# Router logits from fp16 halves, a first image pair in two row parts, and a new order of steps

### What is the reference?

```python
out = conv3x3(binarize(x), binarize(w1))
out = jnp.clip(batchnorm_train(out, gamma1, beta1), -1.0, 1.0)
out = conv3x3(binarize(out), binarize(w2)) + x
x = jnp.clip(batchnorm_train(out, gamma2, beta2), -1.0, 1.0)
t = _to_tokens(x)
t = t + _L1_attn_ref(_ln_t(t), Wt, Wx, bh, Wa, ba)     # tanh scores in a band of 32, softmax
...
logits = tokens.astype(jnp.float32) @ router_w.astype(jnp.float32).T
probs = jax.nn.softmax(logits, axis=-1)
rw, re = jax.lax.top_k(probs, TOP_K)
...
h = jax.nn.gelu(tokens @ w1[e] + b1[e], approximate=False)
y = h @ w2[e] + b2[e]
out = out + combine[:, e:e + 1] * y
```

### What was edited?

The first pair of images is loaded, binarised and packed in two row parts, rows 0 to 14 and the rest; the first convolution starts on its first half with the top part. Ten more warm-up matmuls follow the transposes of the weights. The router's logits come from the fp16 halves of x2 and of the router weights, which GpSimd splits once; a new VectorE step adds the two column groups of logits. The fp32 copy of x2 is gone. The last sum and store are made in two parts. The list ORDER is new as a whole.

```diff
+START_WARM = 10
+PARTS_OF_LAST = ((0, HALF // 2), (HALF // 2, HALF))
+TOP = (SIDE // 2 + 1) * SIDE
...
+                if g == 0:
+                    sp.dma_start(xres[:, 0:2, 0:TOP], x_d[:, 0:2, 0:TOP]).then_inc(s_xtop, 16)
+                    sp.dma_start(xres[:, 0:2, TOP:], x_d[:, 0:2, TOP:]).then_inc(s_x[g], 16)
...
-                sp.wait_ge(s_fin, n + 1)
-                sp.dma_start(out_d[:, j, b * HALF:(b + 1) * HALF], half_of(j, b)).then_inc(s_store, 16)
+                for k, (t0, t1) in enumerate(PARTS_OF_LAST if n == CHAINS - 1 else ((0, HALF),)):
+                    sp.wait_ge(s_fin, n + 1 + k)
+                    sp.dma_start(out_d[:, j, b * HALF + t0:b * HALF + t1], half_of(j, b)[:, t0:t1]).then_inc(s_store, 16)
...
+                if name == "router_halves":
+                    pool.wait_ge(s_cwok, 3)
+                    link(g_.tensor_scalar(rws[:, :], rwT[:, 0, :], W_SCALE, None, ALU.mult))
+                    link(g_.tensor_copy(rwhl[:, 0, :], rws[:, :]))
+                    g_.tensor_tensor(rwhl[:, 1, :], rws[:, :], rwhl[:, 0, :], ALU.subtract).then_inc(s_rw, 1)
...
-                if name == "keep_x2":
-                    act.wait_ge(s_x2b, n + 1)
-                    if n > 1:
-                        act.wait_ge(s_res, n - 1)
-                        act.wait_ge(s_logit, n - 1)
-                    a_.activation(x2T[:, n % 2, :], second[:, 0:HALF], ACT.Copy).then_inc(s_x2T, 1)
...
-            for g in range(2):
-                sign_pair(g)
-                pack(0, g)
+            for rows_, ready in (((0, TOP), s_xtop), ((TOP, T), s_x[0])):
+                dve.wait_ge(ready, 16)
+                t0, t1 = rows_
+                v_.tensor_scalar(bits[:, 0, t0:t1], xres[:, 0, t0:t1], 0.0, CENTRE, ALU.is_ge, ALU.subtract)
...
+            sign_pair(1)
+            pack(0, 1)
...
+                if name == "logit_sum":
+                    dve.wait_ge(s_logit, n + 1)
+                    make((name, n), v_.tensor_reduce(logits, logits_of(n).rearrange("p i h e -> p i e h"), AX_X, ALU.add))
...
             turn_weights(0, psW)
+            warm_up(START_WARM, psX[:, 0, :], squares[:, 0:P], squares)
             pe.wait_ge(s_cwok, 1)
...
                 if name == "logits":
-                    pe.wait_ge(s_x2T, n + 1)
+                    pe.wait_ge(s_split, n + 1)
+                    if n == 0:
+                        pe.wait_ge(s_rw, 1)
+                    high, low = xhl[:, n % 2, 0:HALF], xhl[:, n % 2, HALF:]
                     for i in range(LT):
-                        ins = mm(logits_of(n)[:, i * EXPERTS:(i + 1) * EXPERTS], x2T[:, n % 2, TOK * i:TOK * (i + 1)],
-                                 rwT[:, 0, :],
-                                 start=True, stop=True)
+                        at_ = slice(TOK * i, TOK * (i + 1))
+                        mm(logits_of(n)[:, i], high[:, at_], rwhl[:, :, :], start=True, stop=False, skip_group_check=True)
+                        ins = mm(logits_of(n)[:, i, 0], low[:, at_], rwhl[:, 0, :], start=False, stop=True,
+                                 skip_group_check=True)
```

More of the change, by code:

```diff
@@ L119 @@
[L119 to L148, removed]
@@ L154 @@
[L154 to L163, removed]
@@ L169 @@
-    2, weigh 4 3, weigh 4 4, gelu 5 2, low_x2 1 2, down 4 1, down 4 2, high_t1 1 3, logits 1 2, weigh_values 1
-    3, residual 1 2, weigh 4 5, down 4 3, top 1 2, up 5 2, gate 1 2, up 5 3, top_index 1 2, gelu 5 3, gelu 5 4,
-    add_values 1 3, square_t1 1 3, weigh 4 6, down 4 4, down 4 5, down 4 6, chosen 1 2, high_product 5 1,
-    copy_weights 1 2, down 4 7, low_product 4 4, up 5 4, gelu 5 5, low_product 4 6, turn_t1 1 3, weigh 4 7, gelu
-    5 6, weigh 5 0, gap 1 2, keep_weights 1 2, up 5 5, up 5 6, gelu 5 7, high_product 5 4, gelu 6 0, down 5 0,
@@ L174 @@
-    low_t1 1 3, down 5 1, turn_weights 1 2, up 5 7, up 6 0, down 5 2, widen 1 3, tilt 1 2, weigh 5 1, down 5 3,
-    up 6 1, turn_x2 1 3, gelu 6 1, weigh 5 2, weights 1 2, round_weights 1 2, finish 4 0, t1_sum 1 3, up 6 2, up
-    6 3, logits 1 3, low_product 5 1, rest_weights 1 2, t1_var 1 3, weigh 5 3, weigh 5 4, weigh 5 5, down 5 4,
-    down 5 5, down 5 6, t1_normalise 1 3, weigh 5 6, weigh 5 7, low_product 5 4, low_product 5 6, keep_x2 1 3,
-    top 1 3, gap 1 3, top_index 1 3, chosen 1 3, up 6 4, up 6 5, turn_weights 1 3, tilt 1 3, weights 1 3, down 5
@@ L184 @@
-    up 7 5, up 7 6, high_product 6 4, gelu 7 1, weigh 6 7, weigh 7 0, weigh 7 1, t1_rstd 1 3, gelu 7 2,
-    high_product 6 6, finish 6 0, gelu 7 3, gelu 7 4, low_product 7 1, high_product 7 1, gelu 7 5, down 7 0,
-    gelu 7 6, weigh 7 2, weigh 7 3, down 7 1, down 7 2, weigh 7 4, weigh 7 5, high_product 7 4, weigh 7 6,
-    high_product 7 6, up 7 7, low_product 7 4, low_product 7 6, down 7 3, down 7 4, down 7 5, down 7 6, gelu 7
-    7, weigh 7 7, down 7 7, finish 7 0
+    scale_w1 0 0, window_rstd 0 0, window_rstd 0 1, turn_windows 0 0, batch_norm 0 0, scale_w2 0 0, clip 0 0,
@@ new lines @@
+    window_rstd 0 2, clip 0 1, batch_norm 0 1, batch_norm 0 2, batch_norm 0 3, clip 0 2, clip 0 3, turn_windows
+    0 1, turn_windows 0 2, window_sum 0 0, window_sum 0 1, turn_windows 0 3, window_var 0 0, window_var 0 1,
+    window_sum 0 2, window_sum 0 3, high_w1 0 0, window_var 0 2, window_var 0 3, normalise 0 0, normalise 0 1,
+    normalise 0 2, clip 1 0, normalise 0 3, clip 1 1, clip 1 2, clip 1 3, square_windows 0 0, square_windows 0
+    1, scale_queries 0 0, window_rstd 0 3, scale_keys 0 0, add 0 0, queries 0 0, add 0 1, add 0 2, add 0 3,
@@ new lines @@
+    low_w1 0 0, add 0 4, keys 0 0, spread_rstd 0 0, turn_windows 1 0, turn_windows 1 1, square_windows 0 2,
+    window_sum 1 0, add 0 5, square_windows 0 3, batch_norm 1 0, batch_norm 1 1, batch_norm 1 2, batch_norm 1 3,
+    add 0 6, window_sum 1 1, add 0 7, window_var 1 0, window_rstd 1 0, window_var 1 1, window_sum 1 2,
+    window_sum 1 3, window_rstd 1 1, keep_rstd 0 0, window_var 1 2, turn_windows 1 2, turn_windows 1 3,
+    window_rstd 1 2, score 0 0, normalise 1 0, normalise 1 1, window_var 1 3, normalise 1 2, band 0 0, band 0 1,
@@ new lines @@
+    queries 1 0, band_max 0 0, window_rstd 1 3, band_max 0 1, put_queries 0 0, subtract_max 0 0, subtract_max 0
+    1, score 0 1, square_windows 1 0, square_windows 1 1, score 0 2, score 0 3, keep_warm 0 0, square_windows 1
+    2, band 0 2, score 0 4, score 0 5, sum 0 0, band_max 0 2, score 0 6, score 0 7, widen 0 0, inverse 0 0,
+    turn_scores 0 0, low_w2 0 0, subtract_max 0 2, divide 0 0, scale_queries 1 0, scale_keys 1 0, tanh 0 0, tanh
+    0 1, tanh 0 2, sum 0 1, add 1 0, keys 1 0, spread_rstd 1 0, add 1 1, turn_probs 0 0, band 0 3, add_values 0
@@ new lines @@
+    0, keep_warm 0 1, weigh_values 0 0, tanh 0 3, band_max 0 3, tanh 0 4, add 1 2, add 1 3, add 1 4, score 1 0,
+    tanh 0 5, turn_t1 0 0, square_windows 1 3, score 1 1, router_halves 0 0, tanh 0 6, tanh 0 7, inverse 0 1,
+    high_w2 0 0, keep_scores 0 0, score 1 2, t1_sum 0 0, add 1 5, score 1 3, score 1 4, score 1 5, normalise 1
+    3, t1_var 0 0, divide 0 1, add 1 6, t1_normalise 0 0, add 1 7, turn_x2 0 0, low_x2 0 0, exp 0 0, exp 0 1,
+    turn_probs 0 1, keep_rstd 1 0, put_queries 1 0, score 1 6, keep_probs 0 0, exp 0 2, residual 0 0, tanh 1 0,
@@ new lines @@
+    tanh 1 1, logits 0 0, logit_sum 0 0, t1_rstd 0 0, tanh 1 2, square_t1 0 0, subtract_max 0 3, tanh 1 3, up 0
+    0, top 0 0, tanh 1 4, weigh_values 0 1, gap 0 0, sum 0 2, tanh 1 5, tanh 1 6, high_x2 0 0, top_index 0 0,
+    add_values 0 1, score 1 7, keep_probs 0 1, chosen 0 0, inverse 0 2, tilt 0 0, turn_t1 0 1, weights 0 0, sum
+    0 3, round_weights 0 0, rest_weights 0 0, inverse 0 3, divide 0 2, divide 0 3, turn_weights 0 0, t1_sum 0 1,
+    up 0 1, up 0 2, t1_var 0 1, tanh 1 7, exp 0 3, band 1 0, gate 0 0, t1_normalise 0 1, band_max 1 0,
@@ new lines @@
+    turn_scores 1 0, up 0 3, subtract_max 1 0, gelu 0 0, low_x2 0 1, copy_weights 0 0, turn_probs 0 2, turn_x2 0
+    1, widen 0 1, widen 0 2, residual 0 1, logit_sum 0 1, up 0 4, up 0 5, top 0 1, gap 0 1, top_index 0 1,
+    t1_rstd 0 1, add_values 0 2, chosen 0 1, keep_scores 1 0, tilt 0 1, weights 0 1, square_t1 0 1, low_t1 0 2,
+    round_weights 0 1, logits 0 1, weigh_values 0 2, weigh 0 0, weigh 0 1, weigh 0 2, up 0 6, up 0 7, t1_sum 0
+    2, rest_weights 0 1, t1_var 0 2, keep_weights 0 0, gelu 0 1, gelu 0 2, gelu 0 3, weigh 0 3, keep_probs 0 2,
@@ new lines @@
+    turn_t1 0 2, sum 1 0, t1_normalise 0 2, high_x2 0 1, weigh 0 4, weigh 0 5, weigh 0 6, low_x2 0 2, residual 0
+    2, gelu 0 4, weigh 0 7, gelu 0 5, exp 1 0, logit_sum 0 2, inverse 1 0, down 0 0, down 0 1, down 0 2,
+    turn_weights 0 1, gate 0 1, top 0 2, high_t1 0 2, copy_weights 0 1, down 0 3, add_values 0 3, widen 0 3, up
+    1 0, up 1 1, top_index 0 2, turn_x2 0 2, divide 1 0, turn_probs 0 3, down 0 4, down 0 5, square_t1 0 2, gelu
+    0 6, gelu 0 7, logits 0 2, t1_rstd 0 2, t1_rstd 0 3, keep_weights 0 1, high_x2 0 2, gelu 1 0, keep_probs 0
@@ new lines @@
```

(116 more changed lines are left out.)

30 lines of the change are left out of this document (removed).

### What did one profiled run look like?

The page is one execution under the profiler, slowest core; times in us unless marked ns, Lnnn a source line. Parts: engine busy times, 40 slices in busy tenths (PEclk is TensorE's granted clock), DMA queues, the critical chain, the costliest instruction groups (busy, mean ns, idle before and its releaser), DMA issues.

```text
span 288.6 us, 5082 instructions; the slowest of 8 cores (286.0 to 288.6 us)
## 1 busy us (share of the span) xinstructions
PE 261.4 (91%) x1671; PEld 152.6 (53%) x1671; DVE 242.6 (84%) x597; ACT 212.1 (73%) x396; POOL 57.4 (20%) x72
## 2 busy tenths in 40 slices
PE   6499999998999999987887687889999999999995
PEld 2255555564555555544652243465665657666552
DVE  1448999997799999966899899788879889897884
ACT  1139999895279999998689589779775757856852
POOL 8200000003200000001756368131052110103000
PEclk9999999999999999999999979999999999999999
DMA  6999999100000000000000000071616344541670
GB/s 160 294 330 324 324 318 319 33 0 2 0 0 5 0 0 2 0 0 5 0 3 0 0 2 0 2 217 20 215 16 239 94 160 150 185 172 26 231 279 28
DMA packets 11786, 30.00 MB, mean 104 GB/s; under 512 B 2184, under 2 KB 5360, under 8 KB 11760
## 3 DMA queue, kind: packets, MB, share of 16 engines
q1 hardware_dynamic: 11760, 29.69, 31.8%
HBM read 27.98 MB, written 1.71 MB: 103 GB/s over the span
## 4 chain that ended last, share of the span: by engine, by line
PE 59%; DVE 12%; ACT 11%; DMA 8%; issue 6%; POOL 3%; DVEq 0%; SPq 0%; ACTq 0%; POOLq 0%
PE psA L1319 10%; PE psX L1527 8%; PE psF L1319 6%; PE psW L1319 6%; PE psX L1319 6%; DMA arena<-token_weights 4%; ACT arena L845 3%; DMA arena<-in_x_dram 3%; ACT arena L742 2%; PE psA L1453 2%; PE psA L1502 1%; PE psF L1418 1%; DVE arena L525 1%; PE psX L1502 1%; PE psX L1504 1%
## 5 line engine op out<-in xcount | busy, mean ns | idle before, releaser
L742 ACT ACTIVATE arena<-arena 128x784 bf16<-128x784 f32 (+1 forms) x52 | 44.0, 847 | 0.4
L1527 PE MATMUL psX<-arena,w2f 128*128 128x392 f32 x92 | 37.4, 504 | 0.2 <-DVE arena L1268 0.2
L1268 DVE TENSOR_TENSOR arena<-arena 128x392 f32<-128x392 f32 x64 | 34.4, 566 | 2.5 <-issue 0.8
L1319 PE MATMUL psA<-arena 128*128 128x392 f16 x144 | 28.4, 355 | 5.6 <-DVE arena L959 5.6
L738 ACT ACTIVATE arena<-arena 128x784 f16<-128x784 f32 (+1 forms) x34 | 27.5, 810 | 0.4
L845 ACT ACTIVATE arena<-arena,bh 128x1568 f32<-128x1568 f32 x16 | 24.6, 1594 | 1.7 <-DVE arena L525 1.7
L1319 PE MATMUL psX<-arena 128*128 128x392 f16 x144 | 25.8, 332 | 0.1
L1319 PE MATMUL psW<-arena 128*128 128x392 f16 x144 | 25.8, 332 | 0.0
L1319 PE MATMUL psF<-arena 128*128 128x392 f16 x144 | 25.8, 332 | 0.0
L663 POOL TENSOR_TENSOR bnv<-bnv,neg_half 128x1 f32<-128x1 f32 x2 | 1.2, 576 | 118.7 <-DVE bnv L1026 118.7
L1319 PEld LDWEIGHTS psA<-arena 128*128 128x128 f16 x144 | 14.6, 103 | 18.2 <-issue 8.9
(11 more groups left out here) (220 smaller groups left out, 603.9 us busy)
## 6 DMA issues: line engine op xcount, KB each, us to landing
arena<-in_x_dram SPq DMA_DIRECT2D x16, 784.0 KB, 18.9
arena<-token_weights SPq DMA_DIRECT2D x16, 784.0 KB, 7.4
out_dram<-arena SPq DMA_DIRECT2D x8, 196.0 KB, 8.1
arena<-in_L_conv_w_dram SPq DMA_DIRECT2D x2, 576.0 KB, 13.1
w1f<-in_L_ffn_w_dram SPq DMA_DIRECT2D x1, 512.0 KB, 17.2
w2f<-in_L_ffn_w_dram SPq DMA_DIRECT2D x1, 512.0 KB, 17.5
token_weights<-arena SPq DMA_DIRECT2D x8, 12.2 KB
bh<-in_L_attn_bh_dram SPq DMA_DIRECT2D x4, 0.1 KB
```

What stands on the lines that cost most here:

```text
L742: return a_.activation(squares, v, ACT.Square, accum_out=sums[:, 1, n:n + 1])
L1268: v_.tensor_tensor(weighed[:, v % WEIGHED_RING, :], hidden[:, v % HIDDEN_RING, :], spread[:, b % SPREAD_RING, j * HALF:(j + 1) * HALF], AL ...
L1319: ins = mm(dst[:, b, 0:HALF], cw[:, c, k * P:(k + 1) * P], pad[:, b * ROWS + k // 3:b * ROWS + k // 3 + ROWS, k % 3:k % 3 + SIDE], start=( ...
L1527: mm(acc[:, 0:HALF], w2f[:, j, :], weighed[:, v % WEIGHED_RING, :], start=False, stop=(j == EXPERTS - 1)).then_inc(s_down, 1)
```

### How long did it take before?

| | |
|---|---|
| time, median of 3 runs | 290.41 us (289.76 to 290.54) |
| time of the profiled execution | 290.32 us |
| its span on the slowest core | 288.6 us |
| busy: TensorE, VectorE, ScalarE, GpSimd | 91%, 84%, 73%, 20% |
| transposes of the first convolution's weights | end at 8.06 us |
| the first packed pair is ready | 11.86 us |
| chain that ended last, share of TensorE | 59% |

### What happened to the run time?

The kernel now needs 1.3% less time.

The changed kernel takes 287.19 us (286.62 to 287.38, 4 runs) beside 290.48 us for the kernel before on the same chip: a ratio of 0.9873, 95% interval 0.9841 to 0.9904. The profiled execution took 287.23 us, with a span of 285.5 us on the slowest core (288.6 before). TensorE was busy for 258.2 us of it in place of 261.4.

A forecast was written before the change was run, and what follows sets the result against it. The prediction took TensorE to bound the kernel nearly everywhere, except in the attention stretch. Its terms summed as 290.4 - 2.5 - 0.4 - 0.4 = 287.1 us; it predicted 287.0 us, range 283.0 to 290.6.

The forecast's parts named there:

- the start: First convolution's first pair: ten warm-up matmuls and earlier top rows start it some 0.6 us earlier, mostly full clock; 2.5 us gained.
- the router: Router logits on TensorE: eight fp16 matmuls replace fp32 ones, 0.1 us per group, 0.8 us in all, half on the path.
- the end: Last sum and store at the kernel's close: making them in two overlapping parts gains 0.4 us.
- the first pair ran at half rate: First convolution: first 18 matmuls take 5.81 us, 0.32 each, against 3.06 us, 0.17 each, for later pairs, after TensorE idled.
- the new order: The changed ORDER list: called the unknown, counted as nothing, with a spread of some 3 us.
- the slower side: Attention stretch: new order and longer router path leave TensorE waiting 4 us more, ending at 291.5 us; slower 0.15.

### Why was the prediction right or wrong?

The time was forecast at 287.0 us and came out at 287.19. The direction was right, but three terms of the sum were mis-sized: the start (2.5 us forecast, 1.8 measured), the router (0.4 forecast, 1.4 to 1.5 measured) and the end (0.4 forecast, nothing measured). That they offset each other to within 0.2 us is luck.

**The main cause of the outcome** is the start. With the two start changes alone (first pair in two row parts, ten warm-up matmuls), the kernel took 288.66 us, ratio 0.9937, some 1.8 us under the kernel before; the second convolution starts 2.2 to 2.4 us sooner on the mean of the cores, and keeps that to the end, as the prediction said. With the old start put back in the changed kernel, it takes 289.69 us, and its second convolution starts 1.8 us later (70.87 in place of 69.03 us). The rest comes from the router: with the fp32 router put back alone, the changed kernel rises to 289.07 us, and the mean of its core spans by 1.4 us.

**Right: the first pair ran at half rate.** On the slowest core of the kernel before, 18 matmuls in 5.81 us, 0.32 us each against 0.17 later, are the lower of TensorE's two levels (1.2 and 2.4 GHz), after 3.9 us without work. The profile's clock column read 1.00 there; on five of the other cores it read 0.50 during this pair. So on three cores only the time of one matmul tells the level. On the eight cores before, the first pair took between 5.06 and 6.04 us, though the program is the same. The Trainium skill says of the clock gate ("TensorE: Matmul & The Clock Gate", Part 1, "What's actually happening") that the number of slow matmuls at a kernel's start varies from run to run of the same kernel; this spread, between the cores of one execution, is in line with it.

**Wrong: the mechanism that was to pay for it (2.5 us, most of it from warm-up matmuls that let the first pair run at full clock, and 0.6 us from its earlier start).** Ten warm-up matmuls without the row parts moved the time by 0.1% (290.06 us, an interval that holds no change); the row parts without the warm-up took 288.34 us, no more than both together; the changed kernel without the warm-up took 288.06 us, a ratio of 0.9888 that its interval does not tell from 0.9873. With the row parts alone the first pair starts 2.3 us sooner on the mean of the cores, not 0.6. What bounds the start now, on six of the eight cores, is the landing and packing of the *second* pair (14.55 us on the slowest core, after 1.77 us of idle time). A first pair that starts 2 us sooner at half rate ends about then, and so does one that starts later at full rate. So in the profiled executions the second pair, at 16.5 us before on the mean of the cores, starts at 14.5 us with the warm-up alone, at 14.0 with the row parts alone and at 14.3 with both. The 2.5 us of the term measured 1.8 us in the time and 2.1 us on the mean of the core spans. The warm-up matmuls were also counted at 0.32 us each, ending near 11.3 us. On the slowest core after the change they ran at 0.18 us and ended at 9.7. On three other cores the ten took 2.92 to 3.24 us, and there they cost something: the top rows had been packed by 9.3 to 10.0 us, but the first pair started only at 10.8 to 11.1, behind them.

**Wrong in size: the router (0.1 us a group, 0.8 us in all, half on the path).** TensorE was held 0.63 us by a group of fp32 logits and is held 0.35 us by the fp16 halves: 0.28 us a group, 2.2 us in all, and 1.4 to 1.5 us reach the end. TensorE has hardly an idle moment once attention is done (0.08 us from 240 to 260 us), and between two cores without loss of clock 1.37 of 1.47 us are TensorE's busy time. So the eight copies that ScalarE no longer makes, 4.0 us of its time, hardly matter beside it. The forecast took the fp32 group rightly at 0.6 us, but by its saving of 0.1 us set the eight new matmuls near 0.5 us; they start 0.03 to 0.06 us apart. That the logits now wait for VectorE's low half shows as 0.2 us of idle time on TensorE, and not more, on the slowest core from 118 us to the end.

**About right: the new order at nothing.** The changed kernel with the fp32 router keeps the new order, and its ratio is the same as that of the old order with the new start, 0.9937. The order was not run by itself, so a gain and a loss inside it stay possible; one loss is told below.

**Wrong in size: the end (0.4 us from a last sum and store in two parts).** From the start of the last sum, in the changed kernel that of its first part, to the end of the span it is 2.97 us in place of 2.98 on the mean of the cores. The two parts gain nothing that can be measured.

**Not come about: the slower side.** TensorE was to wait 4 us more in the attention stretch; its waits for ScalarE's tanh grew from 2.6 to 6.3 us on the slowest cores of the two profiled executions, but the stretch from the first matmul of attention to the end became 1.0 us shorter on the mean.

### What carries over to other kernels?

Where the slowest of several cores sets the time, compare the mean over cores too: the warm-up matmuls alone took 1.2 us off the mean of the core spans, and the time stayed within its interval. Before an engine is kept busy through a wait, check when that work ends if it runs slowly: on three cores the warm-up matmuls ended after the data they were to bridge to were ready. Before pricing a slow first piece of work, look at when the second piece's data land, since that bounds what any cure of the first can bring. Where TensorE has no idle time, count what a group holds it for from its first start to the next work's start; the busy time of overlapping matmuls does not tell it. Where a step is split in two, measure from the start of its first part.
